# Token-number and shared tiles turned by quadrant loads and VectorE block turns

## The diff under test

Tiles 2 to 18 of the x stage and tiles 4 to 15 of the shared stage are no longer turned by TensorE. Four DMAs per tile bring each 512-byte piece of a row into another quadrant of 32 partitions (`load_turned`), and one VectorE instruction turns every 32x32 block into bank XT (`turn`). For the shared tiles the rows come back from their copy in HBM into their own place in SBUF, which adds a load that was not there. With this the features of chunk k are those with number 4p + k rather than 128k + p, so the weights are laid out on the host in that order, and the transposes that stay read every fourth element (`every`): those of the first two x tiles, of the x activations, of shared tiles 0 to 3 and of all routed tiles. The first expert's weights are loaded after the store of four x3 tiles and no longer after eight.

```diff
@@ -359,6 +360,18 @@
             nc.tensor.matmul(out_ap, a_hi, b_hi, start=first, stop=False)
             nc.tensor.matmul(out_ap, a_hi, b_lo, start=False, stop=False)
             return nc.tensor.matmul(out_ap, a_lo, b_hi, start=False, stop=last)
+
+        QUADS = P // BLOCK
+
+        def every(row, k):
+
+            return row.rearrange("p (m k) -> p k m", k=KC)[:, k, :]
+
+        def load_turned(tile, source, done):
+
+            for r in range(QUADS):
+                nc.sync.dma_start(tile[r * BLOCK:(r + 1) * BLOCK, :].rearrange("x (a q) -> x a q", a=QUADS),
+                                  source[:, r * P:(r + 1) * P].rearrange("(a x) q -> x a q", x=BLOCK)).then_inc(done, 16)
 
         def plain(split):
 
@@ -515,7 +528,7 @@
             sp.wait_ge(S["zero_filled_x"], 16 * len(fills))
 
             def load_row(ph, source, g, j):
-                sp.dma_start(rows[:, j, :], source[bass.ds(g * P, P)]).then_inc(S[f"{ph}_row{j}"], 16)
+                load_turned(rows[:, j, :], source[bass.ds(g * P, P)], S[f"{ph}_row{j}"])
 
             def store_y(ph, target, g, j):
                 sp.wait_ge(S[f"{ph}_y_out"], g + 1)
@@ -539,8 +552,8 @@
 
             for i in range(TB):
                 sp.wait_ge(scat[i], 16 * (BATCH - 1))
-            load_row("x", xs, 0, 0)
-            load_row("x", xs, 1, 1)
+            for j in range(2):
+                sp.dma_start(rows[:, j, :], xs[j * P:(j + 1) * P]).then_inc(S[f"x_row{j}"], 16)
             sp.wait_ge(S["k_ready"], U)
             load_ct(2)
             load_wo(U - 1)
@@ -554,7 +567,12 @@
 
             def store_x3(t):
                 sp.wait_ge(S["x3_ready"], t + 1)
-                sp.dma_start(x3_rows[t * P:(t + 1) * P], x3(t)).then_inc(S["x3_early_stored" if t < PT else "x3_late_stored"], 16)
+                sp.dma_start(x3_rows[t * P:(t + 1) * P], x3(t)).then_inc(S[f"x3_stored{t % 2}"], 16)
+
+            def turn_x3(t):
+
+                sp.wait_ge(S[f"x3_stored{t % 2}"], 16 * (t // 2) + 16)
+                load_turned(x3(t), x3_rows[t * P:(t + 1) * P], S[f"x3_turned{t % 2}"])
 
             def load_expert(e):
                 at = EXP_AT + e * (UP + DOWN)
@@ -570,13 +588,24 @@
                     sp.dma_start(plain(expert_w[:, e % 2, 2 * lo:2 * lo + 2 * n].rearrange("p (l n) -> p l n", l=2)),
                                  pre_parts[:, :, at + lo:at + lo + n]).then_inc(S[f"{part}_loaded"], 16)
 
-            for t in range(PT):
+            def store_and_turn(t):
+                store_x3(t)
+                if t - 1 >= TURNED_FROM:
+                    turn_x3(t - 1)
+
+            for t in range(TURNED_FROM):
                 store_x3(t)
             sp.wait_ge(S["pre_stored"], 16 * PRE_JOBS)
             sp.wait_ge(S["s_xT_ready"], 1)
             load_expert(0)
+            for t in range(TURNED_FROM, PT):
+                store_and_turn(t)
+            turn_x3(PT - 1)
             for t in range(PT, TILES):
                 store_x3(t)
+                if t > PT:
+                    turn_x3(t - 1)
+            turn_x3(TILES - 1)
             for t in range(TILES):
                 if t == TILES - 2:
@@ -741,8 +770,8 @@
                 nc.gpsimd.indirect_dma_start(out, bass.IndirectOffsetOnAxis(ids_e[:, g:g + 1], 0), x3_early[:, g % E_ROWS, :], None, compute_op=ALU.add).then_inc(S["e_added"], 16)
 
             pool.wait_ge(S["spare_filled"], 32)
-            pool.wait_ge(S["x3_early_stored"], 16 * PT)
-            pool.wait_ge(S["x3_late_stored"], 16 * (TILES - PT))
+            for j in range(2):
+                pool.wait_ge(S[f"x3_stored{j}"], 16 * (TILES // 2))
             pool.wait_ge(S["ids_ready"], 1)
             for g in range(E_AHEAD):
                 gather(g)
@@ -1379,6 +1410,20 @@
                 dve.wait_ge(S[f"{ph}_xT_hi"], g + 1)
                 nc.vector.tensor_tensor(xT_lo[:, :, :], bank[XT][:, :].rearrange("p (k n) -> p k n", k=KC), xT_hi[:, :, :].bitcast(F32), ALU.subtract).then_inc(S[f"{ph}_xT_lo"], 1)
 
+            def turn(tile):
+
+                return nc.vector.transpose(bank[XT][:, :], tile.rearrange("p (a y k) -> p k a y", a=QUADS, y=BLOCK))
+
+            def turn_rows_x(i, j):
+                dve.wait_ge(S["x_xT_lo"], 2 * i + j)
+                dve.wait_ge(S[f"x_row{j}"], 16 * QUADS * i + 16)
+                turn(rows[:, j, :]).then_inc(S["x_xT_ready"], 1)
+
+            def turn_x3(t):
+                dve.wait_ge(S["s_xT_lo"], t)
+                dve.wait_ge(S[f"x3_turned{t % 2}"], 16 * QUADS * (t // 2 - TURNED_FROM // 2) + 16 * QUADS)
+                turn(x3(t)).then_inc(S["s_xT_ready"], 1)
+
             def shared_add(t):
                 dve.wait_ge(S["s_y"], t + 1)
                 row = resid[:, t, :]
@@ -1448,12 +1493,18 @@
             step("x", 0, first=True, between=fourth_y)
             for i in range(TB - 1):
                 y_add(U - 1, i, TAIL_BANKS[1][i])
+            turn_rows_x(1, 0)
             step("x", 1, between=ln_stats_x)
+            turn_rows_x(1, 1)
             ln_apply_x()
-            step("x", 2)
-            step("x", 3)
-            with dve.Fori(4, XEARLY + 1) as g:
-                step("x", g)
+
+            def step_and_turn(i, j):
+                step("x", 2 * i + j)
+                turn_rows_x(i + 1, j)
+
+            step_and_turn(1, 0)
+            step_and_turn(1, 1)
+            by_twos(dve, step_and_turn, 4, XTILES - 2)
 
             def take_x(*tiles):
@@ -1491,6 +1542,8 @@
                     shared_add(g - 1)
                 if g < FULL_STEPS:
                     aT_low_s(g)
+                if TURNED_FROM <= g + 2 < TILES:
+                    turn_x3(g + 2)
 
             by_tile = lambda a, t0, t1: a[:, t0 * EXPERTS:t1 * EXPERTS].rearrange("p (t e) -> p t e", e=EXPERTS)
             over = lambda a, n: a.unsqueeze(2).to_broadcast([P, n, EXPERTS])
@@ -1817,11 +1870,11 @@
                     pe.wait_ge(S["tanh_done"], 3 * (U - 1) + i - 1)
                 output(U - 2, i, TAIL_BANKS[0][i])
 
-            def transpose_rows(ph, i, j):
-                pe.wait_ge(S[f"{ph}_row{j}"], 16 * i + 16)
+            def transpose_rows_x(g):
+                pe.wait_ge(S[f"x_row{g}"], 16)
                 for k in range(KC):
-                    last = nc.tensor.transpose(bank[XT][:, k * P:k * P + P], rows[:, j, k * P:k * P + P], ident[:, :])
-                last.then_inc(S[f"{ph}_xT_ready"], 1)
+                    last = nc.tensor.transpose(bank[XT][:, k * P:k * P + P], every(rows[:, g, :], k), ident[:, :])
+                last.then_inc(S["x_xT_ready"], 1)
 
             def up(ph, g, products, first, between=None, to=0):
@@ -1848,11 +1901,15 @@
                     last = triple(bank[to][:, :], aT_hi[0:w, c, :], aT_lo[0:w, c, :], hi(c, w), lo(c, w), c == 0, c == NCH[ph] - 1)
                 last.then_inc(S[f"{ph}_y"], 1)
 
+            def act_of_chunk(ph, c):
+                c0, w = chunk(ph, c)
+                return every(act_sb[:, 0:D], c) if ph == "x" else act_sb[:, c0:c0 + w]
+
             def transpose_act(ph, g):
...
@@ -1878,8 +1935,6 @@
             def x_step(i, j, last=False, second=True):
                 g = 2 * i + j
                 up("x", g, [matrix(g)], False)
-                if not last:
-                    transpose_rows("x", i + j, 1 - j)
                 if not second:
                     pe.wait_ge(S["y_added"], TB * (U - 1) + 1)
@@ -1921,7 +1976,7 @@
                         last.then_inc(S["s_up"], 1)
                     if j == 0 and between:
                         between()
-                    if j == 1 and g + 1 < TILES:
+                    if j == 1 and g + 1 < TURNED_FROM:
                         transpose_x3(g + 1)
 
             def transpose_act_s(t):
@@ -1971,7 +2026,7 @@
             def transpose_rows_e(i, j):
                 pe.wait_ge(S[f"e_row{j % 2}"], 32 * i + 16 * (j // 2) + 16)
                 for k in range(KC):
-                    last = nc.tensor.transpose(bank[XT][:, k * P:k * P + P], rows[:, j % 4, k * P:k * P + P], ident[:, :])
+                    last = nc.tensor.transpose(bank[XT][:, k * P:k * P + P], every(rows[:, j % 4, :], k), ident[:, :])
                 last.then_inc(S["e_xT_ready"], 1)
 
             def e_step(i, j, first=False, second=True):
@@ -2054,8 +2109,8 @@
         "wv_in": c(f(L0_attn_w_qkv)[:, 2 * HEADS * DH:].reshape(KC, P, GROUPS, TB * DH).transpose(2, 1, 0, 3)),
         "wgates": c(wg.reshape(KC, P, P).transpose(1, 0, 2)),
         "wo_in": c(f(L0_attn_w_out).reshape(HEADS, DH, D)),
-        "pre": c(np.concatenate([flat(chunks(m.T)) for m in f(ctx_2048)] + [flat(chunks(np.concatenate(halves, 0).T)), flat(chunks(sh_down))]
-                                 + [flat(chunks(m)) for pair in zip(up, down) for m in pair] + [np.zeros((P, PRE_COLS - EXP_AT - EXPERTS * (UP + DOWN)), np.float32)], 1)),
+        "pre": c(np.concatenate([flat(m.T) for m in f(ctx_2048)] + [flat(np.concatenate(halves, 0).T), flat(chunks(sh_down))]
```

(24 more changed lines are left out.)

## The program it belongs to

```python
x = x + attention(layernorm(x))          # 16 heads of 128, tanh cap, causal, gated
x = x + by_token_number(layernorm(x), ids, ctx_2048)
x = x + moe(layernorm(x))                # 8 experts, top 2, inner 352, and a shared one of 704

def by_token_number(h, ids, W):          # 4 experts by ranges of the token number
    out = 0
    for e in range(4):
        g = silu(h @ W[e].T)             # W[e]: 512x512, the same matrix three times
        u = h @ W[e].T
        y = (g * u) @ W[e].T
        out = where(expert_of(ids) == e, y, out)
    return out

def moe(h):                              # also: softmax over 8 logits, top 2, weights renormed
    out = (silu(h @ sh_gate.T) * (h @ sh_up.T)) @ sh_down.T
    for e in range(8):
        out += weight[:, e] * ((silu(h @ gate[e].T) * (h @ up[e].T)) @ down[e].T)
    return out
```

## Baseline

| what | value |
|---|---|
| time, median of 3 | 1605.05 us |
| the profiled execution's own time | 1605.0 us |
| its span in the profile | 1603.3 us |
| granted TensorE clock, mean | 0.997 of full |
| busy: PE, PEld, VectorE, ScalarE, GpSimd | 1573.4, 1358.8, 1002.1, 584.0, 449.0 us |
| share of the chain that ended last: TensorE, VectorE, DMA | 92%, 4%, 2% |
| row load of the x stage, 256 KB, issue to landing | 2.6 us (median) |
| store of x3 rows, 256 KB, issue to landing | 2.6 us (median) |
| load of the first expert's up weights, 2816 KB | 15.7 us |

### Its profile

The page is one execution under the profiler, slowest core; times in us unless marked ns, Lnnn a source line. Parts: engine busy times, 40 slices in busy tenths (PEclk is TensorE's granted clock), DMA queues, the critical chain, the costliest instruction groups (busy, mean ns, idle before and its releaser), DMA issues.

```text
span 1603.3 us, 24289 instructions
## 1 busy us (share of the span) xinstructions
PE 1573.4 (98%) x8128; PEld 1358.8 (85%) x8129; DVE 1002.1 (63%) x2190; ACT 584.0 (36%) x997; POOL 449.0 (28%) x378
## 2 busy tenths in 40 slices
PE   7999999999999999999999999999999999999996
PEld 5888888888888888888888887788999988999995
DVE  4898767788767788777787778434652482222221
ACT  4455443334443434434444433333111212333332
POOL 4445322224223234223134121202100003343342
PEclk9999999999999999999999999999999999999998
DMA  8876564577676777676776885653520026778743
GB/s 296 282 294 224 180 207 164 217 288 270 240 263 250 260 282 262 255 262 229 268 289 251 316 309 185 207 202 127 187 104 8 1 79 220 240 217 252 226 85 40
DMA packets 83344, 342.21 MB, mean 213 GB/s; under 512 B 8560, under 2 KB 8560, under 8 KB 77744
## 3 DMA queue, kind: packets, MB, share of 16 engines
q1 hardware_dynamic: 70224, 303.18, 51.7%
q0 software_dynamic: 13024, 37.79, 9.9%
HBM read 220.89 MB, written 120.05 MB: 213 GB/s over the span
## 4 chain that ended last, share of the span: by engine, by line
PE 92%; DVE 4%; DMA 2%; POOL 1%; issue 1%; ACT 0%; POOLq 0%; SPq 0%; ACTq 0%; DVEq 0%
PE bank L359 29%; PE bank L361 29%; PE bank L360 29%; PE bank L1855 1%; PE bank L1974 1%; DMA wqk<-wqk_parts 1%; PE bank L1823 0%; PE bank L1871 0%; POOL store L604 0%; DMA rows<-x_rows,ids_e 0%; DMA wv_raw<-wv_in 0%; PE bank L1649 0%; PE bank L1931 0%; DVE place_hot L1538 0%; DMA out<-x_early,ids_e 0%
## 5 line engine op out<-in xcount | busy, mean ns | idle before, releaser
L645 POOL TENSOR_TENSOR probs<-probs,causal 128x256 f32<-128x256 f32 x126 | 90.7, 741 | 412.2 <-ACT probs L823 412.2
L361 PE MATMUL bank<-store,wqk 128*128 128x512 f32 x512 | 202.1, 395 | 0.0
L359 PE MATMUL bank<-store,wqk 128*128 128x512 f32 x512 | 201.8, 394 | 0.3 <-DMA wqk<-wqk_parts 0.3
L360 PE MATMUL bank<-store,wqk 128*128 128x512 f32 x512 | 201.8, 394 | 0.0
L1204 DVE SCALAR_TENSOR_TENSOR resid<-bank,factor,resid 128x512 f32<-128x512 f32 x256 | 189.4, 742 | 1.2 <-PE bank L361 1.1
L604 POOL TENSOR_TENSOR pre_split<-pre_raw,pre_split 128x1528 fp32r<-128x1528 f32 x34 | 120.6, 3546 | 141.2 <-ACT pre_split L785 141.2
L821 ACT ACTIVATE probs<-bank 128x512 f32<-128x512 f32 x189 | 85.8, 528 | 130.7 <-PE bank L361 130.7
L361 PEld LDWEIGHTS bank<-store,wqk 128*128 128x128 f32 x512 | 96.0, 188 | 22.8
L360 PEld LDWEIGHTS bank<-store,wqk 128*128 128x128 f32 x512 | 96.1, 188 | 20.8
L359 PEld LDWEIGHTS bank<-store,wqk 128*128 128x128 f32 x512 | 96.0, 188 | 20.5 <-DMA wqk<-wqk_parts 0.8
L1198 DVE TENSOR_TENSOR q_lo<-bank,q_hi 128x512 fp32r<-128x512 f32 x64 | 44.3, 692 | 108.0 <-ACT q_hi L868 107.9
(11 more groups left out here) (332 smaller groups left out, 3982.5 us busy)
## 6 DMA issues: line engine op xcount, KB each, us to landing
pre_parts<-pre_split SPq DMA_DIRECT2D x34, 1528.0 KB, 7.0
wqk<-wqk_parts SPq DMA_DIRECT2D x96, 512.0 KB, 4.6
pre_raw<-pre SPq DMA_DIRECT2D x34, 764.0 KB, 7.8
store<-wv_parts SPq DMA_DIRECT2D x12, 2048.0 KB, 9.4
wo<-wo_parts SPq DMA_DIRECT2D x48, 512.0 KB, 8.9
expert_w<-pre_parts SPq DMA_DIRECT2D x8, 2816.0 KB, 11.3
wqk_parts<-wqk SPq DMA_DIRECT2D x16, 1024.0 KB, 5.0
expert_w<-pre_parts SPq DMA_DIRECT2D x8, 1536.0 KB, 8.0
```

The costliest lines, as they stand in the source:

```text
L359: nc.tensor.matmul(out_ap, a_hi, b_hi, start=first, stop=False)
L360: nc.tensor.matmul(out_ap, a_hi, b_lo, start=False, stop=False)
L361: return nc.tensor.matmul(out_ap, a_lo, b_hi, start=False, stop=last)
L645: nc.gpsimd.tensor_tensor(diagonal, diagonal, causal[:, :, :], ALU.mult).then_inc(S["masked"], 1)
```

## Timing with the edit

The kernel needs nearly the same time, 0.45% less.

The change made the kernel faster: 1597.36 us (median of 5 runs, 1595.92 to 1600.79) against 1604.87 us in the same comparison, a ratio of 0.9955 (0.9941 to 0.997). That is 7.5 us where 12 were predicted. The profiled execution took 1598.12 us with a span of 1596.4 us.

What follows compares the result with a forecast made beforehand. TensorE was taken to bound both changed stages. Removing 29 sets at 0.44 us gives 12.8 us, less 0.8 us for small losses: 1605 - 12 = 1593 us, range 1590 to 1602.

Steps and rivals of the forecast that it cites:

- What carried the gain: x and shared stages: TensorE bounds both; 29 sets of four row transposes leave it at 0.44 us each, 12.8 us.
- VectorE at the start of the x stage: End of attention: VectorE's two turns there may cost TensorE up to 1 us.
- 0.8 us for all such things: Whole kernel: allowance taken off the gain for small losses, such as VectorE's two turns at the end of attention.
- The estimate of 0.6 to 1.1 us for a turn: VectorE: one 128x512 turn per tile with a strided source, estimated from a block transpose with reduction of 492 ns.
- the idle 1.94 us of a steady step: x stage: the turn goes behind aT_lo into this VectorE gap, which shrinks to 1.5 us as the step shortens.
- The transposes that stay: 256 remaining TensorE transposes, mostly reading every fourth element: already slow reads, half a matmul's moving pace, so they lose little.
- The rival with twice the cost: Remaining transposes: stride doubles each one's 0.11 us, adding 28 us, ending at about 1620 us; chance of slower 0.12.
- What was right in the shared stage: Shared stage: VectorE has 21 us in 50 free; the store and four loads should mostly be hidden.
- The wait of a microsecond or two: Shared tile 4, the first turned there: VectorE may wait this long, which TensorE should not see.

## Review

### Why the time fell by 7.5 us and not by 12

The time fell because TensorE, which was busy throughout in both stages, had 29 sets of four transposes less to do. It fell by less than forecast mainly for two reasons: 2.2 us were lost at the start of the x stage, where VectorE had no room for the first two turns, and 1.8 us in the routed stage, whose transposes read with a stride now.

**What carried the gain: right.** The prediction said that TensorE bounds both stages and that each set of four row transposes taken from it is worth 0.44 us, 29 sets in all, 12.8 us. TensorE was busy 50 of 50 us from 1050 and again from 1150 us, before and after. The x step fell from 6.41 to 5.97 us, 0.44 us for each tile from tile 4 on, and the shared ones by 0.41 us a turned tile. With the new order of features alone, and all turning still on TensorE, the kernel took 1608.35 us; with the turning moved to DMA and VectorE it took 1597.36 us. That is the main cause of the 7.5 us: 11.0 us gained by the turning, against 3.1 us lost by the stride that came with it, a net of 7.9 us by these runs. The split is not quite clean, since the 11.0 us hold about 1.0 us of stride on the sets that left; what the 64 sets that stay still pay is 39 x 0.045 + 21 x 0.04 + 4 x 0.03 = 2.7 us, an estimate from the steps.

That 0.44 was hit in the x stage is partly luck. With the stride alone an x step took 6.49 us, and the turning brought it to 5.97: 0.52 us for a set, where 0.44 and its own 0.04 of stride are 0.48. The 0.04 us beyond that are unexplained, and they hide the stride of the activation's set, which stays.

**VectorE at the start of the x stage: mis-sized.** The prediction allowed up to 1 us for the two turns there, and 0.8 us for all such things. From x tile 1 to x tile 3 the kernel needed 16.02 us and not 14.66, and two sets' gain of 0.9 us did not arrive: 2.2 us in all. VectorE goes from instruction to instruction there, and a turn of 1.1 us stood ahead of the product that TensorE transposes next. With the first two turned tiles left to TensorE the stretch took 14.42 us and the whole 1595.81 us, though one later turn then waited 1.6 us for its load and cost TensorE 0.5 us. With turns that read the tile in plain order, a turn took 0.72 us and not 1.10, and the stretch 15.43 us. The estimate of 0.6 to 1.1 us for a turn was right at its upper end; what failed was to take the idle 1.94 us of a steady step for the room that the first steps have.

**The transposes that stay: the step that failed.** The prediction said that they would lose little, since their pace is half that of a matmul's moving columns, and put no term for them in the sum. But the strided operand is the one that is loaded as weights: its load went from 141 to 207 ns, and the routed step from 6.69 to 6.74 us, 1.8 us for the 39 sets. The rival with twice the cost, 0.11 us more for each transpose and a time of 1620 us, did not come either; a transpose lost 0.01 us. With the stride alone put into the kernel before, it took 1608.35 us, 3.1 us more; with the routed transposes made contiguous again in the changed kernel the step was 6.69 us and the time 1595.53 us (1593.07 to 1603.5, too wide to show 2 us by itself).

The Trainium skill, page "SBUF — State Buffer", section "Door 1: The DMA port swizzle" (the note on cachelines), says that reads want at least two hits in each 16-byte line, and of how far one can stride for free it gives 4 elements for fp32. Here a stride of four f32, which is one hit in a line, was slower: the weight load took 207 ns where it took 141, the turn 1101 ns where it took 716. That fits the first and not the second; a stride of two was not run.

**What was right in the shared stage.** The prediction said that the store of the shared rows to HBM, their loads back and the turns would be hidden from TensorE. They and the earlier load of the first expert's weights cost TensorE nothing that shows: the stretches with a turned tile are 3.95 us throughout, but for one of 3.68 us behind a stretch that is longer by as much, and TensorE waited 0.5 us from 1105 to 1310 us, before as after. The wait of a microsecond or two that it allowed VectorE for shared tile 4 did not come: no turn of a shared tile waited for its load.

**The rest.** Of the 12.8 us in the sum 5.9 did not show in the profiled spans, which differ by 6.9 us: 2.2 at the start of the x stage, 0.5 in the shared stage, 1.8 in the routed stage and 0.2 just ahead of it, and 1.2 us ahead of x tile 1. That the routed stage was longer by just the 1.8 us of its 39 sets is in part chance: single longer steps come on top in each trace, the first step took 0.4 us more here than before, and the three other kernels whose routed rows are strided took 255.57 to 255.87 us where the changed kernel took 256.34 and the kernel before 254.52. It is the median step that shows the cost of the stride. The 1.2 us are there at x tile 0 already (990.06 us before, 991.26 after), with one strided set ahead of it. The five kernels measured with the new order of features (one of them with the routed weights in the old) reached x tile 1 at 998.73 to 999.49 us, the one profile of before at 998.25 us. Thirteen runs of the kernel before lie 2.5 us apart (1604.05 to 1606.57 us), so this can be chance; it is left open.

### What to carry to other kernels

Where TensorE is full, a transpose is worth what its set takes out of the stream, read from the starts of its neighbours and not from its length; moving it to an idle engine gives that back, but read the idle time of the first and last steps, not only of the steady one. Before features are dealt out with a stride to suit one consumer, count the other readers: here 39 sets which gained nothing paid 0.045 us each. On an engine without slack, look at what an early instruction stands ahead of: here a turn stood ahead of the product that TensorE needed next.

### What the runs showed of the hardware

- An f32 weight load of 128x128 took 138 to 141 ns contiguous and 203 to 208 ns with a stride of 16 bytes (medians), which reached the stream as 0.03 to 0.045 us for a set of four.
- VectorE's block turn of 128x512 f32 from SBUF to PSUM took 716 ns contiguous and 1101 ns with a stride of 16 bytes.
- The 64 KB loads in 512-byte pieces, four for a tile, landed 2.1 us after their issue in the median and 5.6 us at most, and SyncE took about 2 us to issue the four (1.97 us in one case). In the kernel whose first two turned tiles were left to TensorE they took up to 6.1 us, and a turn waited 1.6 us for one, in a stretch where shared weights were loaded too.
